# Feed-forward layers unrolled, stages of several units interleaved on each engine, mixes that read PSUM

## The diff under test

The layer is written out for all 16 units, with no hardware loop and no shared front. Each engine walks over 25 or 26 iterations i and in each handles one stage of several units: statistics of i, normalise i - 2, transpose i - 3, mixes i - 5, square i - 7, values i - 8, gate i - 9. The mixes read the transposed x from PSUM and use mu - 1 (x + (mu - 1) * (x - x_prev)). The square moves from ScalarE to GpSimd. The gate writes its product back to PSUM. ps_t has three buffers, ps_v two, tanh_r four, and the other tiles two or four. The deleted engine bodies stand in the listing above.

```diff
+    NT, NV, NR, NH = 3, 2, 4, 4
...
-        front = Front(nc, m, x_res, consts)
+        stats = m.sb("stats", [P, 2, TU, 6])
+        mean_var = m.sb("mean_var", [P, 2, TU, 2])
+        var_eps, neg_mean = m.sb("var_eps", [P, 2, TU]), m.sb("neg_mean", [P, 2, TU])
+        rstd, shift = m.sb("rstd", [P, NR, TU]), m.sb("shift", [P, NR, TU])
+        xn = m.sb("xn", [P, 2, UC])
         xt = m.sb("xt", [P, 2, SU, SEQ + 1])
         diff = m.sb("diff", [P, 2, UC])
-        xr, xk = m.sb("xr", [P, UC]), m.sb("xk", [P, UC])
-        tanh_r = m.sb("tanh_r", [P, 2, UC])
-        relu_k = m.sb("relu_k", [P, UC])
-        k_act = m.sb("k_act", [P, 2, UC])
-        gated = m.sb("gated", [P, UC])
-        ps_r, ps_k, ps_v = (m.ps(n, [P, UC]) for n in ("ps_r", "ps_k", "ps_v"))
+        xr, xk = m.sb("xr", [P, 2, UC]), m.sb("xk", [P, 2, UC])
+        relu_k, k_act = m.sb("relu_k", [P, 2, UC]), m.sb("k_act", [P, 2, UC])
+        tanh_r = m.sb("tanh_r", [P, NH, UC])
+        ps_t = m.ps("ps_t", [P, NT, UC])
+        ps_k, ps_r = m.ps("ps_k", [P, UC]), m.ps("ps_r", [P, UC])
+        ps_v = m.ps("ps_v", [P, NV, UC])
...
+        def unit(u, c0=0, c1=UC):
+            return x_res[:, u, c0:c1]
+        def valid(u):
+            return 0 <= u < NU
+        LAST_LAG = 9
...
         @block.sync
         def _(sp):
             if out_dram is not None:
...
+                for u in range(NU):
                     sp.wait_ge(x_ready, u + 1)
...
+                    sp.dma_start(out_dram[:, u, :], unit(u)).then_inc(stored, 16)
                 sp.wait_ge(stored, 16 * NU)
         @block.gpsimd
         def _(pool):
             nc.gpsimd.memset(xt[:, :, :, 0:1], 0.0).then_inc(zero_ready, 1)
...
+            def moments(u):
+                pool.wait_ge(mean_ready, u + 1)
+                after(pool, shift_ready, u - 1)
+                nc.gpsimd.tensor_tensor(var_eps[:, u % 2, :], mean_var[:, u % 2, :, 1], consts["eps"][:], ALU.add)
+                nc.gpsimd.tensor_tensor(neg_mean[:, u % 2, :], mean_var[:, u % 2, :, 0], consts["neg_one"][:],
+                                        ALU.mult).then_inc(eps_ready, 1)
+            def root(u):
+                pool.wait_ge(eps_ready, u + 1)
+                after(pool, xn_ready, u - NR + 1)
+                nc.gpsimd.tensor_tensor(rstd[:, u % NR, :], var_eps[:, u % 2, :], consts["neg_half"][:],
+                                        ALU.pow).then_inc(rstd_ready, 1)
+            def offset(u):
+                pool.wait_ge(rstd_ready, u + 1)
+                nc.gpsimd.tensor_tensor(shift[:, u % NR, :], neg_mean[:, u % 2, :], rstd[:, u % NR, :],
+                                        ALU.mult).then_inc(shift_ready, 1)
+            def difference(u):
                 pool.wait_ge(xt_ready, u + 1)
...
+                after(pool, xr_ready, u - 1)
+                nc.gpsimd.tensor_tensor(seqs(diff[:, u % 2, :]), xt[:, u % 2, :, 1:SEQ + 1], xt[:, u % 2, :, 0:SEQ],
                                         ALU.subtract).then_inc(diff_ready, 1)
...
+            def square(u):
+                pool.wait_ge(relu_ready, u + 1)
+                after(pool, v_ready, u - 1)
+                nc.gpsimd.tensor_tensor(k_act[:, u % 2, :], relu_k[:, u % 2, :], relu_k[:, u % 2, :],
+                                        ALU.mult).then_inc(k_act_ready, 1)
+            for i in range(NU + LAST_LAG):
+                if valid(i - 1):
+                    moments(i - 1)
+                if valid(i - 4):
+                    difference(i - 4)
+                if valid(i - 1):
+                    root(i - 1)
+                if valid(i - 7):
+                    square(i - 7)
+                if valid(i - 1):
+                    offset(i - 1)
         @block.vector
         def _(dve):
...
             weights.await_on(dve)
...
+            nc.vector.tensor_scalar_sub(less_r[:], mu_r[:], 1.0)
+            nc.vector.tensor_scalar_sub(less_k[:], mu_k[:], 1.0).then_inc(less_ready, 1)
+            dve.wait_ge(less_ready, 1)
+            def statistics(u):
+                after(dve, mean_ready, u - 1)
+                for j in range(TU):
+                    op = nc.vector.bn_stats(stats[:, u % 2, j, :], unit(u, j * P, (j + 1) * P))
+                op.then_inc(stats_ready, 1)
+            def aggregate(u):
+                dve.wait_ge(stats_ready, u + 1)
+                after(dve, eps_ready, u - 1)
+                for j in range(TU):
+                    op = nc.vector.bn_aggr(mean_var[:, u % 2, j, :], stats[:, u % 2, j, :])
+                op.then_inc(mean_ready, 1)
+            def mix(u, less, out, used, ready):
+                dve.wait_ge(diff_ready, u + 1)
+                after(dve, used, u - 1)
+                nc.vector.scalar_tensor_tensor(out[:, u % 2, :], diff[:, u % 2, :], less[:], ps_t[:, u % NT, :],
+                                               ALU.mult, ALU.add).then_inc(ready, 1)
+            def gate(u):
                 dve.wait_ge(tanh_ready, u + 1)
                 dve.wait_ge(v_ready, u + 1)
...
+                nc.vector.scalar_tensor_tensor(ps_v[:, u % NV, :], tanh_r[:, u % NH, :], 1.0, ps_v[:, u % NV, :],
+                                               ALU.add, ALU.mult).then_inc(gated_ready, 1)
+            def add(u):
                 dve.wait_ge(gated_ready, u + 1)
...
+                nc.vector.scalar_tensor_tensor(unit(u), ps_v[:, u % NV, :], 0.5, unit(u), ALU.mult,
+                                               ALU.add).then_inc(x_ready, 1)
+            for i in range(NU + LAST_LAG + 1):
+                if valid(i):
+                    statistics(i)
+                if valid(i - 9):
+                    gate(i - 9)
+                if valid(i):
+                    aggregate(i)
+                if valid(i - 5):
+                    mix(i - 5, less_k, xk, k_ready, xk_ready)
+                if valid(i - 9):
+                    add(i - 9)
+                if valid(i - 5):
+                    mix(i - 5, less_r, xr, r_ready, xr_ready)
         @block.tensor
         def _(pe):
...
             weights.await_on(pe)
...
+            def transpose(u):
+                pe.wait_ge(xn_ready, u + 1)
+                after(pe, xr_ready, u - NT + 1)
+                for j in range(TU):
+                    op = nc.tensor.transpose(ps_t[:, u % NT, j * P:(j + 1) * P], xn[:, u % 2, j * P:(j + 1) * P],
+                                             consts["ident"][:])
+                op.then_inc(transposed, 1)
+            def keys(u):
+                pe.wait_ge(xk_ready, u + 1)
+                after(pe, relu_ready, u)
+                nc.tensor.matmul(ps_k[:], wk[:], xk[:, u % 2, :], start=True, stop=True).then_inc(k_ready, 1)
+            def receptance(u):
+                pe.wait_ge(xr_ready, u + 1)
+                after(pe, tanh_ready, u)
+                for j in range(TU):
+                    op = nc.tensor.matmul(ps_r[:, j * P:(j + 1) * P], xr[:, u % 2, j * P:(j + 1) * P], wr[:],
+                                          start=True, stop=True)
+                op.then_inc(r_ready, 1)
+            def values(u):
                 pe.wait_ge(k_act_ready, u + 1)
+                after(pe, x_ready, u - NV + 1)
                 for j in range(TU):
...
+                    op = nc.tensor.matmul(ps_v[:, u % NV, j * P:(j + 1) * P], k_act[:, u % 2, j * P:(j + 1) * P],
+                                          wv[:], start=True, stop=True)
                 op.then_inc(v_ready, 1)
...
+            for i in range(NU + LAST_LAG):
+                if valid(i - 3):
+                    transpose(i - 3)
+                if valid(i - 8):
+                    values(i - 8)
+                if valid(i - 5):
+                    keys(i - 5)
+                    receptance(i - 5)
         @block.scalar
         def _(act):
...
             act.wait_ge(zero_ready, 1)
...
+            def normalise(u):
+                act.wait_ge(shift_ready, u + 1)
+                after(act, transposed, u - 1)
+                for j in range(TU):
+                    op = nc.scalar.activation(xn[:, u % 2, j * P:(j + 1) * P], unit(u, j * P, (j + 1) * P),
+                                              ACT.Identity, bias=shift[:, u % NR, j:j + 1],
+                                              scale=rstd[:, u % NR, j:j + 1])
+                op.then_inc(xn_ready, 1)
+            def copy_xt(u):
+                act.wait_ge(transposed, u + 1)
+                after(act, diff_ready, u - 1)
+                nc.scalar.copy(xt[:, u % 2, :, 1:SEQ + 1], seqs(ps_t[:, u % NT, :])).then_inc(xt_ready, 1)
+            def rectify(u):
                 act.wait_ge(k_ready, u + 1)
...
+                after(act, k_act_ready, u - 1)
+                nc.scalar.activation(relu_k[:, u % 2, :], ps_k[:], ACT.Relu).then_inc(relu_ready, 1)
+            def squash(u):
+                act.wait_ge(r_ready, u + 1)
+                after(act, gated_ready, u - NH + 1)
```

(89 more changed lines are left out.)

## The program it belongs to

```python
def layernorm(x):                       # over the 128 channels
    return (x - mean(x)) / sqrt(var(x) + 1e-5)

def ffn(x):                             # x is already normalised
    x_prev = concatenate([zeros, x[:, :-1, :]], axis=1)
    xr = mu_r * x + (1 - mu_r) * x_prev
    xk = mu_k * x + (1 - mu_k) * x_prev
    r = sigmoid(xr @ W_r.T)
    k_act = square(relu(xk @ W_k.T))
    return r * (k_act @ W_v.T)

x = x + attention(layernorm(x))
x = x + ffn(layernorm(x))
x = x + mamba(layernorm(x))
x = x + ffn(layernorm(x))
```

## The kernel as it stood

| what | value |
|---|---|
| median time | 1358.42 us |
| profiled execution, its own time | 1359.26 us |
| its span in the profile | 1357.4 us |
| VectorE busy | 1185.3 us (87%) |
| GpSimd busy | 1145.4 us (84%) |
| TensorE busy | 1129.1 us (83%) |
| ScalarE busy | 792.5 us (58%) |
| mean granted TensorE clock | 0.956 of full |

### Profiler output for the unedited kernel

The page is one execution under the profiler, slowest core; times in us unless marked ns, Lnnn a source line. Parts: engine busy times, 40 slices in busy tenths (PEclk is TensorE's granted clock), DMA queues, the critical chain, the costliest instruction groups (busy, mean ns, idle before and its releaser), DMA issues. The chain is left out here.

```text
span 1357.4 us, 15347 instructions
## 1 busy us (share of the span) xinstructions
PE 1129.1 (83%) x3680; PEld 596.7 (44%) x3680; DVE 1185.3 (87%) x1495; ACT 792.5 (58%) x1397; POOL 1145.4 (84%) x787
## 2 busy tenths in 40 slices
PE   5999999677678988989889889798898897977576
PEld 3767666455433343333333334333333333423355
DVE  4999999767459999999999999999999999899576
ACT  3444444267566657667566566675665666643475
POOL 5887888467249999999999999999999999999464
PEclk9999999879789999999999999998999999989799
DMA  4000000000033203023032030230321303300011
GB/s 173 2 0 0 0 0 0 1 1 0 0 125 125 97 28 126 15 111 125 1 125 102 24 125 15 110 125 1 125 76 49 125 1 124 126 0 0 16 47 62
DMA packets 14808, 78.26 MB, mean 58 GB/s; under 512 B 2849, under 2 KB 3617, under 8 KB 6433
## 3 DMA queue, kind: packets, MB, share of 16 engines
q1 hardware_dynamic: 14752, 77.70, 14.4%
HBM read 72.98 MB, written 4.72 MB: 57 GB/s over the span
## 5 line engine op out<-in xcount | busy, mean ns | idle before, releaser
L797 POOL TENSOR_TENSOR mamba_states<-mamba_states,mamba_b_all 128x1024 f32<-128x1024 f32 x256 | 597.4, 2359 | 30.0 <-DVE mamba_states L850 29.8
L850 DVE TENSOR_TENSOR_SCAN mamba_states<-mamba_decay,mamba_states 128x1024 f32<-128x1024 f32 x256 | 577.3, 2274 | 11.8 <-ACT mamba_decay L1076 11.6
L897 PE MATMUL mamba_ps_y<-mamba_states,ident 128*128 128x512 f32 x1024 | 497.3, 616 | 41.5 <-POOL mamba_states L797 41.4
L1076 ACT ACTIVATE mamba_decay<-mamba_delta,mamba_a_neg 128x510 f32<-128x510 f32 x512 | 331.0, 680 | 200.5 <-DVE mamba_states L850 198.3
L897 PEld LDWEIGHTS mamba_ps_y<-mamba_states,ident 128*128 128x128 f32 x1024 | 192.9, 195 | 304.8 <-issue 213.2
L840 DVE TENSOR_TENSOR mamba_states<-mamba_ps_dx,mamba_b_all 128x1024 f32<-128x1024 f32 x176 | 211.7, 1204 | 13.1 <-ACT mamba_ps_dx L1067 12.7
L791 POOL TENSOR_TENSOR mamba_states<-mamba_dx,mamba_b_all 128x1024 f32<-128x1024 f32 x80 | 188.6, 2358 | 0.1
L552 PE MATMUL att_ps_sum<-att_kv,att_triangle 128*128 128x288 f32 x512 | 142.1, 410 | 18.0 <-POOL att_kv L422 17.2
L422 POOL TENSOR_TENSOR att_kv<-att_qk,att_v_one 128x1152 f32<-128x1152 f32 x64 | 137.7, 2172 | 9.0 <-DVE att_qk L465 7.6
L552 PEld LDWEIGHTS att_ps_sum<-att_kv,att_triangle 128*128 128x128 f32 x512 | 91.4, 191 | 49.6 <-POOL att_kv L422 21.6
L897 PE MATMUL mamba_ps_y<-mamba_xc,mamba_d_diag 128*128 128x512 f32 x64 | 43.0, 759 | 70.7 <-DVE mamba_y_gated L858 70.7
(11 more groups left out here) (124 smaller groups left out, 1544.8 us busy)
## 6 DMA issues: line engine op xcount, KB each, us to landing
mamba_b_all<-b_rows SPq DMA_DIRECT2D x64, 1024.0 KB, 7.8
out_x<-x_res SPq DMA_DIRECT2D x16, 256.0 KB, 2.0
x_res<-in_x SPq DMA_DIRECT2D x1, 3584.0 KB, 13.9
x_res<-in_x SPq DMA_DIRECT2D x1, 512.0 KB, 3.7
conv_w<-in_conv_w SPq DMA_DIRECT2D x1, 512.0 KB, 4.2
b_rows<-mamba_b_t SPq DMA_DIRECT2D x16, 32.0 KB, 1.6
w_in<-in_W_in SPq DMA_DIRECT2D x1, 256.0 KB, 9.8
w_dt<-in_W_dt SPq DMA_DIRECT2D x1, 256.0 KB, 9.7
```

The lines of the kernel that those rows point to most:

```text
L797: nc.gpsimd.tensor_tensor(states[:, k % NSC], states[:, k % NSC], b_all[:, ph % 2, GS * j:GS * (j + 1), :], ALU.mult).then_inc(read_out, 1)
L850: nc.vector.tensor_tensor_scan(flat, decay[:, k % ND].rearrange("p n s t -> p (n s t)"), flat, 0.0, ALU.mult, ALU.add).then_inc(scanned, 1)
L897: return nc.tensor.matmul(out, lhsT, rhs, start=start, stop=stop)
L1076: op = nc.scalar.activation(decay[:, k % ND, g, :, 1:SEQ], seqs(delta[:, ph % 2, h, :])[:, :, 1:SEQ], ACT.Exp, scale=a_neg[:, h, n:n + 1])
```

## Expected

The chain through all engines was taken to bound the feed-forward layers; 20.5 + 29.4 + 12 + 2 + 7.5 + 3 gave 74.5 us a layer, 19 less than 93.7. Twice that, 38, was cut to 34: 1324 us, range 1313 to 1339.

## Measured

New time over old: 0.9651, so faster.

The changed kernel takes 1311.1 us (median of four runs, 1309.97 to 1312.55) against 1358.38 us: a ratio of 0.9651, 95% interval 0.9635 to 0.9668. That is 47.3 us less, where 34 were forecast; the time lies 1.9 us under the range.

The account below looks back on a forecast made before the run.

Parts of the forecast that it names:

- waits along the chain: Feed-forward layers before: the chain through all engines, few units under way, bounds the layer at 4.8 us a unit.
- The half clock: TensorE at half clock throughout: over 6 us a unit, kernel near 1391 us; slower at all had chance 0.03.
- 4.2 us for a full iteration: Changed feed-forward layers: a full iteration comes near its busiest engine, VectorE at 3.9 us, and with hand-overs takes 4.2 us.
- 3.9 us of VectorE work a unit: Feed-forward layers: VectorE's 15.16 us busy in 20 us, at about 5 us a unit, taken as 3.9 us.
- 0.3 for hand-overs: Full iteration: what hand-overs between engines add to VectorE's 3.9 us to reach 4.2 us.
- The 3.9: Full iteration: VectorE's work for one unit, 3.9 us, from its busy time in the window before.
- to the gate of unit 0: Start of a changed feed-forward layer: first gate comes later, after nine partly filled iterations, about 20.5 us.
- seven full iterations: Middle of a changed feed-forward layer: seven iterations at 4.2 us each, 29.4 us.
- four without statistics: Late in a changed feed-forward layer: four iterations without statistics at 3.0 us each, 12 us.
- last mixes, last unit, store and close: End of a layer: last mixes 2 us, last unit's chain to its add 7.5, store and close 3.
- the allowance: Whole kernel: of 38 us summed for both layers only 34 were forecast, as the fixed order gives some stalls.
- VectorE bounds it: Full iterations of the feed-forward layers: length comes near the busiest engine, VectorE at 3.9 us a unit.

## Review

### Why the direction was right and the size fell short

**The cause.** The main cause of the 47 us is the distance between the stages of a unit on each engine. Before, the steps of neighbouring units stood so close that each engine waited for the step just ahead, 4.8 us a unit with no engine over 76% busy late in the second layer. With an iteration between nearly all steps that wait for one another (transpose and copy, and mixes and matmuls, still share one), the engines fill: 3.4 to 3.6 us for a full iteration. The runs bear it out from both sides. Everything of the change but the distance, more buffers included, gave 1353.0 us (ratio 0.9955); the distance with its buffers, without the new operations, gave 1327.8 us (0.9775), some 30 of the 47 us. Writing the loops out, which is part of both, gave 1356.7 us (0.9987) by itself, near 2 us.

**The rest is the lighter operations, and they pay because of the distance.** In the close order that was run they are worth, with their buffers, 0.9987 - 0.9955 = 0.3% of the time; in the far order 0.9775 - 0.9651 = 1.2%, about 17 us. Undone one by one in the changed kernel, each is worth some 15 us: with the mixes reading SBUF again it took 1325.9 us (ratio 0.9758), with the square back on ScalarE 1325.0 us (0.976). The two do not add up: with both undone, and the gate's product in SBUF, the kernel still takes only 1327.8 us. GpSimd, without the square, is busy 16.68 of 20 us there and has room for its stretched operations.

**What the prediction had right.** It said that waits along the chain bound the layer at 4.8 us a unit, that a full iteration would come near its busiest engine, and that GpSimd's small operations would shrink from up to 0.71 us: they are at 0.20. The half clock, named as the way to a slower kernel, did not come: the granted clock was 1.00 (2.4 GHz) in full iterations, with TensorE busy 19.92 of 20 us, and 0.77 on average ahead of the first gate.

**The step that failed: 4.2 us for a full iteration.** It was made of 3.9 us of VectorE work a unit plus 0.3 for hand-overs, and it measured 3.55 us. The 3.9 was 15.16 us busy in 20 us times "about 5 us" a unit, which is 3.8, as are the four units in that window. And recorded busy time is more than the work takes back to back. The trace of before shows it in a stretch of VectorE where one operation follows the other:

```profile
1301.77 0.69 DVE L250 SCALAR_TENSOR_TENSOR ffn_gated<-ffn_tanh_r,ffn_ps_v 128x512 f32<-128x512 f32 x1 [1.93 <-ACT ffn_tanh_r L330]
1302.60 0.69 DVE L253 SCALAR_TENSOR_TENSOR x_res<-ffn_gated,x_res 128x512 f32 x1
1303.21 0.87 DVE L127 BATCH_NORM_STATS2 ffn_stats<-x_res 128x6 f32 x4
1304.12 0.18 DVE L133 BATCH_NORM_AGGREGATE ffn_mean_var<-ffn_stats 128x2 f32<-128x6 f32 x1
...
1305.71 0.68 DVE L250 SCALAR_TENSOR_TENSOR ffn_gated<-ffn_tanh_r,ffn_ps_v 128x512 f32<-128x512 f32 x1
```

From gate to gate these are 3.94 us, against 3.55 after. The add, which needs the gate directly ahead of it, starts 0.83 us after the gate's start, and the aggregate 0.91 us after the start of the statistics that it needs. After the change another operation stands between each such pair, and what follows starts 0.59 us after a gate and 0.78 us after statistics. That is 0.37 of the 0.39 us. In busy time, a gate then counts 0.10 us less and statistics 0.09; and before, VectorE stopped behind its last mix in two of the four units, whose length counts in full there, which is 0.05 us a unit. Together they are the 0.24 us from 3.79 to 3.55. The Trainium skill, page "Perfetto Trace Analysis", section "Optimizing Scalar/DVE Operations", says that a part of an instruction's profiled latency overlaps with the next instruction; the trace agrees, with lengths that add up to 4.03 us in an iteration of 3.55 us.

The 0.3 us for hand-overs was nothing: VectorE takes up six groups of operations in an iteration, each behind a semaphore, and has no idle time. The Trainium skill, page "VectorE: DVE Perf Modes", section "The DRAIN you can't avoid", says that a semaphore after each operation costs nothing extra; the trace agrees where the waited-for operation is not the one directly ahead, with 3.55 us from statistics to statistics, and not where it is, as the 0.83 us from gate to add show. GpSimd, the engine next to it, had been put at 3.8 us and takes 3.43 us.

How the sum came out in the second layer:

| term | forecast us | measured us |
|---|---|---|
| to the gate of unit 0 | 20.5 | 22.3 |
| seven full iterations | 29.4 | 24.1 |
| four without statistics | 12.0 | 11.9 |
| last mixes, last unit, store and close | 12.5 | 11.9 |
| layer | 74.5 | 70.2 |

The seven iterations are six of 3.55 us and one of 2.8. The second miss is small: 3 us for store and close were counted for both layers, but the first layer stores nothing and took 67.3 us; 2.1 us of its difference to 70.2 lie behind the last gate. The third is the allowance: 38 us were summed and 34 forecast, "as the fixed order on four engines will give some stalls". In full iterations VectorE and GpSimd have none. Had the sum used 7 x 3.55 = 24.9 in place of 29.4 us, a layer would have come to 70.0 us and the gain to 2 x (93.7 - 70.0) = 47 us. That this meets the measured 47.3 us is partly luck, as smaller errors cancel in it: the two layers together gave 49.9 us, and the rest of the kernel took 2.4 back.

**A tighter reading than "VectorE bounds it".** With one of VectorE's two mixes left out, its load fell from 3.55 to 2.9 us a unit, and the kernel took 1309.8 us (ratio 0.9642 against 0.9651), no measurable gain. So VectorE, though it is the busiest engine in a full iteration, does not set the length of the layer. As far as the traces show, GpSimd does for its middle part: it goes on at 3.43 us an iteration with no idle time, with or without that mix, and VectorE makes up what it has fallen behind once it has no statistics to take. Taking work off GpSimd alone was tried only by moving the square to ScalarE, which then held the iteration at 3.8 us. TensorE's 19.92 of 20 us busy are no bound either: its modelled ends fill the time, but where its groups follow one another soonest it goes from keys to keys in 3.08 us (1264.84 to 1267.92). ScalarE waits 0.33 us an iteration for GpSimd's shift, so it needs 3.10. A next step would have to take work from GpSimd and VectorE together, down to some 3.1 us; that was not tried.

**Left open.** In the second layer the first gate comes 4.6 us later than before (22.3 after 17.7 us), in the first 2.7 us later, with the early stages of eight later units ahead of unit 0's last ones. Whether a shorter lead would keep the full iterations as short was not tried, nor was a smaller distance, nor how much of the gain each added buffer is needed for.

### What to carry to other kernels

Where every engine waits in turn for its neighbour, look for the ring that closes over two engines within one iteration, and put an iteration between its steps before making any operation cheaper: here cheaper operations were worth 0.3% in the close order and 1.2% in the far one. To forecast the full iteration, add up intervals between starts of back-to-back operations for each engine, and add nothing for hand-overs that are an iteration old. Put another operation between one and the next that needs its result: the add behind its gate started 0.24 us later than an operation that did not need it. When an engine shows 100% busy, count its instructions as well, as its time may hold waits for another engine (with the mixes from SBUF, VectorE did 60 instructions in 20 us, without such waits 69, both times recorded as busy 20.00 us); and take some work off it before calling it the bound.

### What the runs showed of the hardware

- A VectorE mix with two SBUF inputs and a 128x512 GpSimd operation that reads SBUF keep each other out, and each one's recorded time holds most of the wait for the one that began first. With the mixes read from SBUF, a mix of 0.71 us lasted 1.32 us beside a GpSimd subtraction of 1.04, and GpSimd's root went from 1.01 to 1.45 us and its square from 1.04 to 1.32. GpSimd's root reads only 128x4: where it had begun 0.04 us before such a mix (the far order with the old operations), both kept their lengths, 1.01 and 0.72 us. With one mix input in PSUM, none of the waits shows: 0.71, 1.01 and 1.04 us side by side. The Trainium skill, page "GPSIMD Engine Reference", section "Specifications", lists the SBUF interfaces as shared with VectorE, with contention for operations of two SBUF inputs; the trace agrees, and it is VectorE as well as GpSimd that waits.
- Consecutive VectorE operations overlap in the records by about 0.08 us: a gate recorded at 0.68 us is followed 0.59 us after its start. When the next operation waits for the gate's own result, it starts 0.83 us after the gate's start.
- A VectorE gate that reads and writes the same PSUM tile takes 0.69 us, as one that writes to SBUF did.
- An engine loop costs little here: writing it out on all engines in the two feed-forward layers gave 0.13%.
